# Expert tiles in rounds of six per pair, their rows turned by VectorE, and a regrouped end

## What was changed

Seven things are changed together.

- A pair of expert tiles gets six rounds, so that no round between the first and the last expert tile is without expert work.
- `turn_rows` is gone from TensorE. The rows of a pair are loaded by four DMAs in place of one, each of which puts one block of 32 channels on 32 partitions, and VectorE's transpose of 32 by 32 blocks makes `xgT` from them, out of SBUF. The loads wait for `xgT_ready` in place of `xgT_ps`.
- The results are gathered from quad 200 on, one in a quad, in place of from quad 224 on, two in a quad.
- The row of shifts is stored ahead of the loads of the first head's operands.
- The final turns of all four parts come in one group, then the four products with Wo.
- VectorE adds the four parts first and only then tests the softmax sums.
- SyncE stores the output before the branch is decided.

```diff
 SCATTER_AT = 16
-ROUNDS_A_PAIR = 7
+ROUNDS_A_PAIR = 6
 LATE_AT = 10
...
 EARLY = HALF_HEADS - EXACT
-GATHER_AT = 224
-GATHERS_A_QUAD = 2
+GATHER_AT = 200
 ISQ8 = float(1.0 / np.sqrt(D))
...
 PROJ_BANKS = (2, 3, 0, 1, 2, 3, 0, 1, 2, 3, 0, 1, 7, 5, 7, 5)
-SUM_BANKS = (4, 6, 7, 0)
+SUM_BANKS = (4, 6, 5, 0)
 SPREAD = 4.3
...
                 else:
-                    sp.wait_ge(xgT_ps, 2 * k - 2)
+                    sp.wait_ge(xgT_ready, 2 * k - 2)
                 half = k % 2
-                sp.dma_start(xg[:, 2 * half:2 * half + 2, :], tiles_x[:, 2 * k:2 * k + 2, :]).then_inc(xg_ld[half], 16)
+                for j in range(4):
+                    sp.dma_start(xg[32 * j:32 * j + 32, 2 * half:2 * half + 2, :].rearrange("s a (i d) -> s (a i) d", d=32),
+                                 slots_x[2 * P * k:2 * P * k + 2 * P, 32 * j:32 * j + 32].rearrange("(a s) d -> s a d", s=32)
+                                 ).then_inc(xg_ld[half], 16)
...
             store_part(1, 1)
+            store_shifts(0)
             sp.wait_ge(scratch_wr, 4 * 16)
...
             load_operands(sp, h, qa[0], ka[:, 0, :], 0, aug_ld[0])
-            store_shifts(0)
             sp.wait_ge(shift_wr, 16)
...
+            def store_out(r):
+                for q in range(4):
+                    sp.wait_ge(fin_ready, 4 * r + q + 1)
+                    sp.dma_start(out_v[:, 4 * q:4 * q + 4, :], total[:, 4 * q:4 * q + 4, :]).then_inc(out_wr, 16)
+                sp.wait_ge(out_wr, 4 * r * 16 + 4 * 16)
+
+            store_out(0)
             with run_again(sp):
                 attend_whole()
-                sp.wait_ge(fin_ready, 8)
-            for q in range(4):
-                sp.wait_ge(fin_ready, q + 1)
-                sp.dma_start(out_v[:, 4 * q:4 * q + 4, :], total[:, 4 * q:4 * q + 4, :]).then_inc(out_wr, 16)
-            sp.wait_ge(out_wr, 4 * 16)
+                store_out(1)
...
                     head_values(w // QUADS + 1)
-                j = GATHERS_A_QUAD * (w - GATHER_AT)
+                j = w - GATHER_AT
                 if j == 0:
...
                     pool.wait_ge(pv_done, w)
-                    for k in range(GATHERS_A_QUAD):
-                        gather_result(j + k)
+                    gather_result(j)
...
             def rows_out(m):
-                dve.wait_ge(xgT_ps, m + 1)
+                dve.wait_ge(xg_ld[m // 2 % 2], (m // 4 + 1) * 4 * 16)
                 after(dve, g_ready, m - 1)
-                nc.vector.tensor_copy(xgT[:, m % 2, :], ps[:, SIDE_BANK, 0:P]).then_inc(xgT_ready, 1)
+                nc.vector.transpose(xgT[:, m % 2, :], xg[:, m % 4, :]).then_inc(xgT_ready, 1)
...
+            def add_attention(r, q):
+                dve.wait_ge(fin_ps, 4 * r + q + 1)
+                nc.vector.tensor_tensor(total[:, 4 * q:4 * q + 4, :], acc[:, 4 * q:4 * q + 4, :],
+                                        ps[:, SUM_BANKS[q], :].rearrange("p (t d) -> p t d", t=4), ALU.add).then_inc(fin_ready, 1)
+
+            dve.wait_ge(y_added, 2 * NT)
+            for q in range(4):
+                add_attention(0, q)
             dve.wait_ge(sums_kept, H)
...
             nc.vector.tensor_reduce(fine[:], in_range[:, 1, :], AX, ALU.add).then_inc(fine_ready, 1)
-
-            def add_attention(r, q):
-                dve.wait_ge(fin_ps, 4 * r + q + 1)
-                nc.vector.tensor_tensor(total[:, 4 * q:4 * q + 4, :], acc[:, 4 * q:4 * q + 4, :],
-                                        ps[:, SUM_BANKS[q], :].rearrange("p (t d) -> p t d", t=4), ALU.add).then_inc(fin_ready, 1)
-
-            dve.wait_ge(y_added, 2 * NT)
-            for q in range(2):
-                add_attention(0, q)
             dve.wait_ge(fine_ps, 1)
-            then(nc.vector.tensor_scalar(missing[:], ps[0:1, 5, 0:1], -1.0, float(H * S), ALU.mult, ALU.add))
+            then(nc.vector.tensor_scalar(missing[:], ps[0:1, 7, 0:1], -1.0, float(H * S), ALU.mult, ALU.add))
             nc.vector.tensor_copy(again[:], missing[:]).then_inc(again_ready, 1)
-            for q in range(2, 4):
-                add_attention(0, q)
+
             def attend_whole():
                 dve.wait_ge(whole_cs, 16)
+                dve.wait_ge(out_wr, 4 * 16)
                 for n in range(16):
...
-            def turn_rows(m):
-
-                pe.wait_ge(xg_ld[m // 2 % 2], m // 4 * 16 + 16)
-                after(pe, xgT_ready, m)
+            def widen(m, b, ready):
+
                 if m == 0:
...
                     pe.wait_ge(slot_ready, 1)
-                after(pe, hidT_ready, m)
-                for c in range(0, DM, 32):
-                    ins = nc.tensor.matmul(ps[c:c + 32, SIDE_BANK, 0:P], xg[:, m % 4, c:c + 32], ident[:], start=True, stop=True,
-                                           tile_position=(0, c))
-                ins.then_inc(xgT_ps, 1)
-
-            def widen(m, b, ready):
-
                 pe.wait_ge(staged_ld[m % STAGES], (m // STAGES + 1) * 32)
                 pe.wait_ge(xgT_ready, m + 1)
+                after(pe, hidT_ready, m)
                 after(pe, y_copied, m)
...
                         result(m - 1)
-                    if m < TILES:
-                        turn_rows(m)
                 elif step == 1 and m < TILES:
...
-            def project_half(r, half):
-                for step in (project, project_out):
-                    for q in (2 * half, 2 * half + 1):
-                        step(r, q)
+            def project_all(r):
+                for q in range(4):
+                    project(r, q)
+                for q in range(4):
+                    project_out(r, q)
...
             turn_out(H - 1)
-            project_half(0, 0)
+            project_all(0)
             pe.wait_ge(fine_ready, 1)
-            nc.tensor.matmul(ps[0:1, 5, 0:1], ones[:, 0:1], fine[:], start=True, stop=True).then_inc(fine_ps, 1)
-            project_half(0, 1)
+            nc.tensor.matmul(ps[0:1, 7, 0:1], ones[:, 0:1], fine[:], start=True, stop=True).then_inc(fine_ps, 1)
...
                 attend_whole()
-                project_half(1, 0)
-                project_half(1, 1)
+                project_all(1)
```

More of the change, by code:

```diff
@@ L249, in build @@
         xg_ld, y_wr = ([sem(f"{n}{half}") for half in range(2)] for n in ("xg_ld", "y_wr"))
-        xgT_ps, xgT_ready, a_ready, g_ready, gate_ready, a_taken = (
-            sem(n) for n in ("xgT_ps", "xgT_ready", "a_ready", "g_ready", "gate_ready", "a_taken"))
+        xgT_ready, a_ready, g_ready, gate_ready, a_taken = (
+            sem(n) for n in ("xgT_ready", "a_ready", "g_ready", "gate_ready", "a_taken"))
         hidT_ready, y_ready, y_copied, gather_ld, y_added = (
```

## What the kernel has to compute

```python
x  = L0_attn_x                      # (1, 2048, 128)
xn = layernorm(x)
# attention, H = 16 heads, D = 8
q, k, v = proj(Wq) * mod, proj(Wk) * mod, proj(Wv) * mod
scores = einsum('bhid,bhjd->bhij', q, k) / sqrt(D) * cos_mat    # cos(2 pi (i - j) / S)
w = softmax(scores); w = (w + roll(w, 1)) / sqrt(2)
attn = einsum('bhij,bhjd->bhid', w, v) -> (S, 128) @ Wo
# experts, F = 352
logits = ...                        # small attention over the 8 experts
top_logits, idx = top_k(logits, 2); scores = softmax(top_logits)
for e in range(8):
    a, g = split(x_rep @ w1[e].T);  he = silu(a) * g @ w2[e].T
    out += where(expert_ids == e, he, 0)
return x + attn + (out * scores).sum over the 2 choices
```

## The kernel as it stood

| | before |
|---|---|
| median of 3 executions | 639.25 us (638.85 to 640.01) |
| the profiled execution | 639.43 us, span 637.4 us |
| busy over the span: PE / ACT / DVE / POOL | 570.0 (89%) / 519.4 (81%) / 204.7 (32%) / 86.4 (14%) us |
| mean granted TensorE clock | 0.979 of full speed |
| 200 to 300 us, rounds with expert work: PE / ACT busy | 94.57 / 83.23 us of 100 |
| 580 to 600 us, rounds without it: PE / ACT busy | 17.46 / 18.78 us of 20 |
| first and last start of `turn_rows` (L1205) | 158.3 and 544.6 us |
| the last add of attention (L1041) | starts at 632.24 us |
| the last store of the output (L529) | issued at 633.0 us; such stores land 2.9 to 4.0 us after issue |

### One profiled run, no edit

How to read it: one execution, slowest core, us unless ns; L and a number is a source line. 1 busy time by engine, 2 the same in 40 slices (tenths; PEclk the granted TensorE clock), 3 DMA queues, 4 the chain that set the end, 5 groups by cost and what they waited for, 6 DMA issues and landing times.

```text
span 637.4 us, 15898 instructions
## 1 busy us (share of the span) xinstructions
PE 570.0 (89%) x6404; PEld 210.4 (33%) x6404; DVE 204.7 (32%) x493; ACT 519.4 (81%) x487; POOL 86.4 (14%) x95
## 2 busy tenths in 40 slices
PE   2968987889999999999999999999999999888885
PEld 1431211112344334343433434334344344321213
DVE  6945450202213324232332324333233112100053
ACT  2749789789888888888888888888888788889991
POOL 5100063455000000000000000000000000047600
PEclk9969997799999999999999999999999999999999
DMA  8631061213643233322322222222322210011102
GB/s 232 190 122 59 19 162 40 66 34 85 181 142 102 72 99 88 86 85 79 93 88 82 85 86 89 83 87 67 105 88 83 88 45 10 15 30 51 54 1 68
DMA packets 42333, 53.27 MB, mean 84 GB/s; under 512 B 6748, under 2 KB 31862, under 8 KB 42002
## 3 DMA queue, kind: packets, MB, share of 16 engines
q1 hardware_dynamic: 39762, 47.73, 25.2%
q0 software_dynamic: 2048, 4.20, 2.2%
q10 hardware_dynamic: 448, 0.30, 0.2%
HBM read 38.55 MB, written 13.63 MB: 82 GB/s over the span
## 4 chain that ended last, share of the span: by engine, by line
PE 56%; ACT 19%; issue 16%; DVE 3%; DMA 3%; SPq 2%; ACTq 0%; DVEq 0%
PE ps L1302 23%; ACT big L671 16%; PE ps L1283 16%; PE ps L1218 5%; PE ps L1228 5%; ACT cs L663 2%; PE ps L1111 2%; PE ps L1205 1%; PE ps L1309 1%; PE ps L1319 1%; DMA acc<-in_L_attn_x 1%; DVE store L757 1%; DMA qk_parts<-store 1%; PE ps L1258 1%; PE ps L1096 1%
## 5 line engine op out<-in xcount | busy, mean ns | idle before, releaser
L671 ACT ACTIVATE big<-ps 128x1536 f32<-128x1536 f32 (+1 forms) x410 | 480.7, 1247 | 83.4 <-PE ps L1283 83.0
L1302 PE MATMUL ps<-big,vh 128*32 128x512 f32 x2048 | 279.5, 607 | 0.0
L1283 PE MATMUL ps<-qa,ka 49*128 49x512 f16 x896 | 165.0, 391 | 37.6 <-ACT big L671 32.5
L1283 PEld LDWEIGHTS ps<-qa,ka 49*128 49x128 f16 x896 | 39.0, 94 | 241.8 <-ACT big L671 218.7
L1302 PEld LDWEIGHTS ps<-big,vh 128*32 128x32 f32 x2048 | 65.7, 110 | 55.6 <-issue 46.2
L978 DVE TENSOR_REDUCE m<-ps 128x1 f32<-128x512 f32 x64 | 44.3, 692 | 87.0 <-PE ps L1319 87.0
L1218 PE MATMUL ps<-xgT,store 128*32 128x128 f32 x1716 | 66.8, 277 | 0.4 <-DMA store<-in_L_ffn_w 0.4
L554 POOL COPY vh<-vaug 128x144 f32 x16 | 6.8, 426 | 418.6 <-PE ps L1302 400.9
L1218 PEld LDWEIGHTS ps<-xgT,store 128*32 128x32 f32 x1716 | 45.8, 109 | 27.9 <-issue 27.2
L925 DVE SCALAR_TENSOR_TENSOR cs<-cs,ps 128x384 f32<-128x384 f32 x39 | 21.6, 554 | 71.1 <-ACT cs L663 71.1
L572 POOL DMA_INDIRECT slots_x<-attnT,slot x32 | 33.8, 1055 | 77.4 <-PE ps L1302 75.6
(11 more groups left out here) (168 smaller groups left out, 241.3 us busy)
## 6 DMA issues: line engine op xcount, KB each, us to landing
store<-in_L_ffn_w SPq DMA_DIRECT2D x39, 352.0 KB, 3.0
store<-in_L_ffn_w SPq DMA_DIRECT2D x39, 192.0 KB, 3.1
qk_parts<-store SPq DMA_DIRECT2D x8, 512.0 KB
qa<-qk_parts SPq DMA_DIRECT2D x27, 128.0 KB
slots_x<-vh SPq DMA_DIRECT2D x5, 512.0 KB, 5.6
cs<-slots_x SPq DMA_DIRECT2D x20, 128.0 KB, 3.1
slots_y<-y SPq DMA_DIRECT2D x19, 128.0 KB, 3.1
ka<-qk_parts SPq DMA_DIRECT2D x31, 64.0 KB, 2.4
```

What stands on the lines that cost most here:

```text
L671: nc.scalar.activation(probs[:, prob_of(tiles[0]):prob_of(tiles[-1]) + 1, :], ps[:, bank_of(tiles[0]):bank_of(tiles[-1]) + 1, :], ACT.Exp, ...
L1283: ins = nc.tensor.matmul(ps[:, bank_of(n), :], k[at:at + KQ, P * o:P * o + P], q[at:at + KQ, CW * c:CW * c + CW], start=True, stop=True, t ...
L1302: ins = nc.tensor.matmul(ps[32 * c:32 * c + 32, O_BANKS[p % 2], :], vh[:, p % 2, o + 8 * b, :], probs[:, prob_of(n), :], start=k == 0, sto ...
```

## A guess before measuring

TensorE was taken to set the pace of rounds that finish an expert tile. Turns 8.3 us and start 2.4 us, with six rounds and end at nothing, sum to 10.7 us: 628.5 us, range 624.5 to 633.0.

## Timing with the edit

The edit saved 0.93% of the run time.

The changed kernel took 634.68 us (median of 9 executions, 631.16 to 636.03) against 640.26 us (10 executions) for the kernel before: a ratio of 0.9907, 95% interval 0.9886 to 0.9928, so 5.6 us or 0.9% faster. The forecast was 628.5 us, with 633.0 us as its upper end. The profiled execution took 630.69 us (span 628.6 us), the quickest on record for its kernel, so its span can't be set against that of before for the whole difference; its stages can be read.

A forecast was written before the change was run, and what follows sets the result against it.

The forecast's parts named there:

- The forecast's way to the slower side: Expert work: row pieces land late, VectorE stands at the transpose, 20 pairs lose some 0.7 us each, about 641.5; slower 0.05.
- The turns, sized 8.3 us: Expert tiles: row turns leave TensorE, freeing 0.22 us of queue room each, 8.6 us over 39 tiles, 8.3 taken.
- Six rounds, counted as nothing: Expert pairs: 20 rounds without expert work move to the end, about 2.2 us each in either place, so no gain.
- The start, sized 2.4 us: Kernel start: shift row stored first, read at about 37.4, first scores near 39.5 instead of 42.01, 2.4 us gained.
- The end, counted as nothing: Kernel end: last add some 0.8 us earlier, given back by the branch behind the stores with the sums' test.

## Afterwards

### Why the prediction was wrong

**What was forecast, and what came.** Faster by 10.7 us, to 628.5, with 624.5 to 633.0 as the range; measured 5.6 us faster, 634.68 against 640.26 us. The direction was right, the time lay outside the range.

**The main cause: the first expert weights stood behind the cut row loads in the queue.** The change cuts each load of a tile pair's rows into four DMAs. At the start of the expert work two pairs are loaded, so eight issues in place of two stand in SyncE's queue ahead of the first expert weights: 3.79 us of issuing in place of 0.92. TensorE, which had waited 0.4 us for these weights, waits 3.5 us. Around the end of that wait its granted clock fell to half, for 3.4 us in one trace and 6.8 us in another, of which 3.4 and 5.1 us were work.

With nothing altered but the weights queued ahead of the row loads, the changed kernel took 629.45 us, 10.4 us below the 639.82 of the kernel before in the same session (ratio 0.9844) and within 1 us of the forecast; TensorE then waited for no transfer at that place, and the clock stayed at its full level from 150 to 200 us. The reverse holds too: cutting the row loads of the kernel before in four, and nothing else, cost 2.3 us by the medians (1.4 to 4.4 by the interval) with 3.1 us of waits for transfers in place of 0.4.

From the first widening (the first expert product) to the last head's result, three traces with the wait took 454.2 to 455.4 us and the one without it 452.9. So the low clock adds 1.3 to 2.5 us to the 3 us of the wait itself. The Trainium skill ("TensorE: Matmul & The Clock Gate", section "HAM oscillation") says that waits for transfers can throttle TensorE so that the work behind them starts cold; the traces agree, with a granted clock of 0.50 behind waits of 3.3 and 3.5 us.

**The step that failed.** The prediction asked of the row loads whether their packets land in time, and answered with the steady state: "issued eight rounds, over 20 us, ahead". That was right for the pairs that follow, where VectorE waited for no row load, and for the packets themselves: a piece lands in 2.4 us where the whole took 3.1. It put nothing in its sum for the queue, and left out two things. One is what a row load costs the queue that issues it. The profile before shows 0.92 us for two of them; that a piece of a quarter of the size costs no less, 0.45 us at the median, only the runs show. The other is the first pair, where nothing is ahead. There the profile before has the weights issued at 157.84 us, right behind the rows, and TensorE already waiting 0.4 us for them, so the slack was none.

The forecast's way to the slower side had the right culprit with the wrong mechanism, a wait of 0.7 us at each of 20 pairs, 14 us in all (with which its 641.5 us should have read 642.5). It is one wait, once.

**The turns, sized 8.3 us.** Turning the rows on TensorE was priced as the room between two weight loads, 0.22 us a tile, and one tile compared in both kernels confirms it with 0.21 us. Over the stage the sum is smaller. With the turns on VectorE and the seven rounds and late gathers of the kernel before kept, the copies of the 39 results go from 1.9 us behind that kernel's to 4.5 us ahead: 6.4 us. At some tiles nothing was gained; why isn't settled.

**Six rounds, counted as nothing.** 633.9 us with six (the median of the 15 executions of the changed kernel in its two runs) and 634.88 with seven, and 2.1 us less in the traces' expert stage, the moved gathers included. At most a small gain, which the times don't separate from none.

**The start, sized 2.4 us.** The first scores came 2.6 us earlier in one trace of the changed kernel and 1.9 in the other. With the old order put back in the changed kernel it took 637.62 us, 3.7 us more than the 633.9 of all its executions, so the start was undersized by a little over 1 us. TensorE also spent less time at half clock with the new order, 6.9 to 10.2 us in place of about 13.7 around the first scores, which may be that part; no run isolates it.

**The end, counted as nothing.** The last add came 1.3 us earlier after the last head's copy, and the span ended 2.1 us later after the last add: a net loss of 0.9 us in the trace. The test of the sums and the branch now stand behind the adds. With the old end put back the kernel took 633.91 us, no different; in its trace TensorE ran part of the end at half clock, which cost some 1.4 us and hides the 0.9.

**The sum again**, from traces and medians, an estimate: turns and rounds -8.8 (461.7 to 452.9 us), start -3.7, end +0.9, wait for weights and its clock +4.4 (633.9 to 629.45). Together -7.2 us, against -5.6 to -6.7 us in the two runs of the changed kernel. The terms have some 1 us of play each: against the 633.09 us of the same session the start is worth 4.5 us and the wait 3.6. Without the wait the terms give -11.6 us where 10.7 were forecast, but not one by one: the turns brought less than forecast, the rounds and the start more. That the kernel with the weights ahead came within 1 us of 628.5 is luck in part.

### What to carry to other kernels

When a DMA is cut into pieces, count the issues on the queue before the packets, and look at what stands behind them in that queue at its first use, not only in the steady state. A one-off wait of TensorE costs more than its length when the clock falls with it, here 1.3 to 2.5 us on 3; read the granted clock of the microseconds behind it. Where a stage is entered, loads that depend on nothing recent (here the weights, which could be issued 30 us earlier) belong ahead of those that wait for data.

### What the hardware showed unexpectedly

VectorE's block transpose of 128 by 128 f32, SBUF to SBUF, took 302 ns at the median of 39, about as long as the 292 ns of the copy out of PSUM that it replaces:

```profile
L922 DVE STREAM_TRANSPOSE xgT<-cs x39: 300/302/311, 154.0 to 487.5; 128x128 f32<-128x128 f32 x39
```

The Trainium skill ("VectorE: DVE Perf Modes", section "The three transpose paths") states that this transpose works on blocks of 32 by 32 alone. No run here tries a larger block; the four strided loads bring the blocks to their places, and their issues were the price.

Cutting a load into four didn't quarter its issue cost: 80 issues had a median of 0.45 us, against 0.43 for the 20 whole ones before. And much the same wait, 3.3 to 3.5 us, came with 3.4 us at half clock in some executions and with 6.8 us in others. In those with 6.8 us the clock fell while TensorE was still waiting, in those with 3.4 us about when it had resumed.

After the branch value is written at 623.57 us, the changed kernel's span lasts another 5.0 us; SyncE spends 3.1 us of it waiting for TensorE's queue. Before, the value was written at 629.58 us, the stores were issued behind it, and SyncE's wait for TensorE's queue was 0.2 us. With the old end put back in the changed kernel it was 0.2 us again. What TensorE's queue does in that time the profile doesn't show.

```profile
SPq L122 <- PEq L122: 3.1, 1, 3.1
```
